# A five-layer graph network on one core: the last layer's sorted rows in two parts, the first streamed while the second is still being scattered

## What was changed

The chunks are split: part 0 is the first CA = 38, part 1 the last CB = 14. The places by source are counted for each part on its own (a second histogram in GAT and in RGCN, read out between two loops), so the messages of part 0 fill the first 128 * 38 * 62 rows of `by_src` in order and those of part 1 the rest.

In GINE all work goes by half chunks of JE = 31 edges, double buffered (`HE`, `EA`, `MSG`). Halves of the chunks 0 to 38 go as before. From chunk 39 on, each engine's order is one half of new messages (`edge_half`) and then three sub-chunks of 31 sorted rows of part 0 (`sum_sub` on DVE, `turn_sub` on PE, `store_sub` on ACT, `load_sub` on SP); chunk 51 has two for each half. That makes 24 groups of one half and three subs, and two groups with two subs: the 76 subs of part 0. PE turns the sorted rows through the identity into four PSUM banks (`WS`), ACT repeats the flags once for all four pieces into `SREP`, DVE writes the running state into column 0 of `WS`, and `SOT` is double buffered. After the last scatter the 28 subs of part 1 follow, while POOL gathers the ends of part 0 into `got_a`; then the ends of part 1 are gathered, and both are added. The nodes stage begins with two operations of DVE over all 98 tiles. In RGCN, ACT repeats the flags once for each chunk (`REP2`) instead of four times.

```diff
+CA = 38
+CB = CH - CA
+JE = J // 2
+JE1 = JE + 1
+NH = -(-JE // SUMS)
+SUBS_A = 2 * CA
+SUBS_B = 2 * CB
+PER_CHUNK = 6
+FULL = SUBS_A // PER_CHUNK
...
+        part_sums = [dram(f"part_sums{k}", (P * n * J, D)) for k, n in enumerate((CA, CB))]
...
+        SR = cut(0, 2, JE1, D + 1)
+        at_so = 2 * JE1 * (D + 1)
+        SO = cut(at_so, 2, JE, D)
+        at_sot = at_so + 2 * JE * D
+        SOT = [cut(at_sot + b * D * JE1, D, JE1) for b in range(2)]
+        at_srep = at_sot + 2 * D * JE1
+        SREP = [cut(at_srep + b * PF * JE1, PF, JE1) for b in range(2)]
...
+        REP2 = [cut(at_rep + b * PF * J1, PF, J1) for b in range(2)]
...
+                    def load_half(i, c0, h):
+                        sp.wait_ge(he_t, i * 8 + (8 * c0 + 4 * h + 4))
+                        sp.dma_start(HE[:, h, 1:JE1].rearrange("p j d -> p (j d)"),
+                                     he[:, span(i * w + (c0 * w + h * w // 2), w // 2)]).then_inc(he_in[h], 16)
+                        sp.wait_ge(edge_sum, i * (2 * NH) + (2 * NH * c0 + NH * h + 1))
+                        sp.dma_start(EA[:, h].rearrange("p j d -> p (j d)"),
+                                     ea[:, span(i * w + (c0 * w + h * w // 2), w // 2)]).then_inc(ea_in[h], 16)
+                    def load_sub(i, per, n0):
+                        part = part_of(n0)
+                        first = n0 - SUBS_A * part
+                        v = JE * (D + 1)
+                        b = n0 % 2
+                        sp.wait_ge(scanned, i * (4 * per) + (4 * n0 + 4))
+                        sp.dma_start(SR[:, b, 1:JE1].rearrange("p j f -> p (j f)"),
+                                     sorted_rows(part).rearrange("p j f -> p (j f)")[:, span(i * (per * v) + first * v, v)]).then_inc(sr_in[b], 16)
...
+                    load_before(0)
+                    with sp.Fori(0, FULL) as i:
+                        for h in range(2):
+                            load_half(i, CA + 1, h)
+                            for k in range(PER_CHUNK // 2):
+                                load_sub(i, PER_CHUNK, PER_CHUNK // 2 * h + k)
+                    for h in range(2):
+                        load_half(0, CH - 1, h)
+                        for k in range(2):
+                            load_sub(0, 0, FULL * PER_CHUNK + 2 * h + k)
+                    load_before(1)
+                    with sp.Fori(0, SUBS_B // 2) as i:
+                        for k in range(2):
+                            load_sub(i, 2, SUBS_A + k)
...
+                    def scatter_half(i, h):
+                        pool.wait_ge(idx_ready, i * 2 + ((CH + 2) * len(SUMMED) + h + 1))
+                        pool.sem_inc(chunk_begun, 1)
+                        for j in range(JE):
+                            if j % SUMS == 0:
+                                pool.wait_ge(xs_ready, i * (2 * NH) + (NH * h + j // SUMS + 3))
+                                pool.sem_inc(chunk_begun, 1)
+                            pool.indirect_dma_start(
+                                out=by_src, out_offset=bass.IndirectOffsetOnAxis(ap=idx[:, h, j:j + 1], axis=0),
+                                in_=MSG[:, h, j, :], in_offset=None).then_inc(scat[h], 16)
...
+                    with pool.Fori(0, CA) as i:
+                        for h in range(2):
+                            scatter_half(i, h)
+                    count_rows(0)
+                    with pool.Fori(CA, CH) as i:
+                        for h in range(2):
+                            scatter_half(i, h)
                     for b in range(2):
-                        pool.wait_ge(scat[b], 16 * J * (CH // 2))
-                    pool.iota(src8[:, 0:EPP].bitcast(F32), pattern=[[1, EPP]], base=-1, channel_multiplier=0,
-                              allow_small_or_imprecise_dtypes=True).then_inc(consts, 1)
-                    with pool.Fori(0, CH // 2) as i:
-                        for b in range(2):
-                            pool.wait_ge(flag_in, i * 2 + (b + 1))
-                            pool.sem_inc(chunk_begun, 1)
-                            pool.tensor_copy(SREP[:, b].rearrange("p (f j) -> p f j", j=J1)[:, :, 1:J1],
-                                             bc(cont[:, bass.ds(i * (2 * J) + b * J, J)], 1, D)).then_inc(srep_in, 1)
+                        pool.wait_ge(so_out[b], 16 * CA + 16)
+                    pool.wait_ge(tail, GINE + 1)
+                    count_rows(1)
+                    gather_ends(l, GINE, part_sums[0], got_a, end_i)
                     for b in range(2):
-                        pool.wait_ge(so_out[b], 16 * (CH // 2) + 16)
-                    pool.wait_ge(tail, l + 1)
-                    gather_ends(l)
+                        pool.wait_ge(so_out[b], 16 * CH + 16)
+                    pool.wait_ge(tail, GINE + 2)
+                    gather_ends(l, GINE + 1, part_sums[1], got[GINE], start_i)
...
+                            act.copy(REP2[1 - b][:, :, 1:J1],
+                                     bc(cont[:, bass.ds(i * (2 * J) + (b + 1) * J, J)], 1, PF)).then_inc(r_rep, 1)
...
+            def edge_half(i, c0, h, first=False):
+                act.wait_ge(xs_scan, i * 8 + (8 * c0 + 4 * h + 4))
+                act.copy(REPH[:, :, 1:JE1], bc(cont[:, span(i * J + (c0 * J + h * JE), JE)], 1, PF))
+                act.wait_ge(he_in[h], i * 16 + (16 * c0 + 16))
+                act.wait_ge(he_carry, i * 2 + (2 * c0 + h + 1))
+                for q in range(PIECES):
+                    if q >= 2:
+                        act.wait_ge(xs_scan, i * 8 + (8 * c0 + 4 * h + 4 + q - 1))
+                    act.copy(WE[q % 2].rearrange("p (f j) -> p f j", f=PF),
+                             HE[:, h, :, piece(q)].rearrange("p j f -> p f j")).then_inc(he_t, 1)
+                if not first:
+                    act.wait_ge(scat[h], i * (16 * JE) + 16 * JE * c0)
+                for k in range(NH):
+                    j0, j1 = SUMS * k, min(SUMS * (k + 1), JE)
+                    act.wait_ge(edge_sum, i * (2 * NH) + (2 * NH * c0 + NH * h + k + 6))
+                    act.activation(MSG[:, h, j0:j1, 0:D],
+                                   ps[:, 2 + k % 2, 0:(j1 - j0) * D].rearrange("p (j d) -> p j d", d=D),
+                                   ACT.Relu).then_inc(xs_ready, 1)
+            def repeat_flags(i, per, n0):
+                b = n0 % 2
+                act.wait_ge(flag_in, i * per + (n0 + 1))
+                act.wait_ge(scanned, i * (4 * per) + (4 * n0 + 4))
+                act.copy(SREP[b][:, :, 1:JE1], bc(cont[:, span(i * (per * JE) + n0 * JE, JE)], 1, PF)).then_inc(srep_in, 1)
+            def store_sub(i, per, n0, more=True):
+                b = n0 % 2
+                part = part_of(n0)
+                half = 2 * PF
+                for g in range(2):
+                    act.wait_ge(scanned, i * (4 * per) + (4 * n0 + 8 + 2 * g + 2))
+                    if g == 0:
+                        act.wait_ge(so_out[b], i * (8 * per) + (16 * (n0 // 2) + 16))
+                    act.copy(SO[:, b, :, half * g:half * (g + 1)],
+                             SOT[b][:, half * g:half * (g + 1), 1:JE1].rearrange("p f j -> p j f")).then_inc(so_copied, 1)
+                    if g == 0 and more:
+                        repeat_flags(i, per, n0 + 1)
+                act.wait_ge(so_copied, i * (2 * per) + (2 * n0 + 6))
+                first = (n0 - SUBS_A * part) * JE
+                act.dma_start(part_sums[part].rearrange("(p j) f -> p j f", p=P)[:, span(i * (per * JE) + first, JE), :],
...
+                    def turn_sub(i, per, n0):
+                        b = n0 % 2
+                        pe.wait_ge(sr_in[b], i * (8 * per) + (16 * (n0 // 2) + 16))
+                        for q in range(PIECES):
+                            pe.wait_ge(scanned, i * (4 * per) + (4 * n0 + 4 + q + 1))
+                            pe.matmul(WS[:, piece(q), 1:JE1], ident[:, :],
+                                      SR[:, b, 1:JE1, piece(q)].rearrange("p j f -> p f j"),
+                                      start=True, stop=True).then_inc(turned, 1)
...
+            def edge_half(i, c0, h, first=False):
+                at = i * J + (c0 * J + h * JE)
+                dve.wait_ge(edge_sum, i * (2 * NH) + (2 * NH * c0 + NH * h + NH + 1))
+                for q in range(PIECES):
+                    dve.wait_ge(he_t, i * 8 + (8 * c0 + 4 * h + 8 + q + 1))
+                    dve.tensor_tensor_scan(XS[:, piece(q), :].rearrange("p f j -> p (f j)"),
+                                           REPH.rearrange("p f j -> p (f j)"), WE[q % 2], 0.0,
+                                           ALU.mult, ALU.add).then_inc(xs_scan, 1)
+                dve.wait_ge(xs_scan, i * 8 + (8 * c0 + 4 * h + 8))
+                dve.tensor_copy(HE[:, 1 - h, 0, :], XS[:, :, JE]).then_inc(he_carry, 1)
+                if not first:
+                    dve.wait_ge(scat[h], i * (16 * JE) + 16 * JE * c0)
```

(79 more changed lines are left out.)

517 lines of the change are left out of this document (254 added, 263 removed).

## The computation

```python
h = relu(layernorm(x))
message = relu(h[dst] + edge_attr)                      # 412500 x 64
message_reduce = segment_sum(message, src, 12500)       # summed by SOURCE
h2 = (1 + eps) * h + message_reduce
y = relu(layernorm(h2 @ W1 + b1) * ln_g + ln_b) @ W2 + b2
x = x + y
```

## Baseline

| | before |
|---|---|
| median of 3 runs | 22625.53 us (22614.69 to 22635.05) |
| profiled execution, first to last instruction | 22612.4 us |
| POOL busy | 16406.3 us (73%), 17069 instructions |
| DVE busy | 10606.4 us (47%) |
| ACT busy | 5420.1 us (24%) |
| PE busy | 5315.5 us (24%) |
| last layer: scatter stage | 17472 to 21577 us |
| last layer: sorted pass | 21577 to 22348 us |
| last layer: ends and nodes | 22348 to 22612 us |

### One profiled run, no edit

One profiled execution on the slowest core, in us unless ns is written; L12 is line 12 of the kernel. 1 busy time (PEld: TensorE's weight loads), 2 busy tenths in 40 slices (PEclk: granted clock), 3 DMA queues, 4 the chain that ended last, 5 costly groups with the idle time before them and its releaser, 6 DMA issues.

```text
span 22612.4 us, 178140 instructions
## 1 busy us (share of the span) xinstructions
PE 5315.5 (24%) x30665; PEld 3877.6 (17%) x30665; DVE 10606.4 (47%) x9483; ACT 5420.1 (24%) x4707; POOL 16406.3 (73%) x17069
## 2 busy tenths in 40 slices
PE   2000000020000001222222266666662222222201
PEld 1000000010000001222222255555552000000001
DVE  2444444324444443566666568888884111111166
ACT  1222222222222221111111132222221211121175
POOL 6777777677777776777777667777776777777733
PEclk9999999999999999666666655555555666666655
DMA  6323232232323222222222232222222222222164
GB/s 200 81 77 83 77 83 77 78 98 77 83 76 81 78 77 46 62 65 60 60 65 60 60 93 60 59 64 59 64 59 62 84 76 77 77 79 81 66 237 161
DMA packets 847877, 1844.16 MB, mean 82 GB/s; under 512 B 426633, under 2 KB 461157, under 8 KB 792777
## 3 DMA queue, kind: packets, MB, share of 16 engines
q0 software_dynamic: 544128, 569.36, 13.0%
q10 hardware_dynamic: 88736, 721.35, 8.1%
q1 hardware_dynamic: 214441, 548.67, 7.1%
HBM read 1007.48 MB, written 929.23 MB: 86 GB/s over the span
## 4 chain that ended last, share of the span: by engine, by line
POOL 67%; issue 24%; PE 3%; DVE 2%; DMA 2%; ACT 1%; ACTq 0%; POOLq 0%; SPq 0%; DVEq 0%
POOL region L682 53%; POOL by_src L772 12%; DMA region<-by_src 1%; POOL q_rel L743 1%; PE ps L1201 1%; PE ps L1240 1%; ACT region L1033 1%; PE ps L1203 1%; DVE region L1575 1%; ACT ps L1041 0%; POOL h_edge L755 0%; PE ps L1242 0%; DVE region L1604 0%; POOL q_one L743 0%; ACTq L828 0%
## 5 line engine op out<-in xcount | busy, mean ns | idle before, releaser
L682 POOL DMA_INDIRECT region<-table,idx x12688 | 11973.6, 944 | 3936.9 <-issue 3875.9
L772 POOL DMA_INDIRECT by_src<-region,idx x3224 | 3122.5, 969 | 1008.0 <-issue 1000.7
L1985 DVE TENSOR_TENSOR region<-ps,region 128x248 f32<-128x248 f32 (+1 forms) x156 | 74.5, 477 | 3897.5 <-DMA region<-table,idx 3897.5
L1249 PE MATMUL ps<-ident,region 128*68 128x128 f32 (+1 forms) x3 | 1.3, 444 | 7982.3 <-DVE region L2048 7982.3
L1804 DVE TENSOR_TENSOR region<-ps,region 128x2048 bf16<-128x2048 f32 x833 | 1846.0, 2216 | 18.2 <-DVE region L1798 8.2
L899 ACT COPY region<-region 128x4216 f32<-128x4216 f32 (+1 forms) x156 | 1182.2, 7578 | 2477.3 <-DVE region L2031 2477.3
L1145 PE MATMUL ps<-region 98*128 98x128 f32 x6448 | 1658.4, 438 | 323.6 <-DVEq L1870 192.8
L1570 DVE CAST region<-src 128x62 f32 (+1 forms) x52 | 11.6, 224 | 3462.6 <-DMA by_src<-region,idx 3462.4
L1240 PE MATMUL ps<-region,ident 128*128 128x512 f32 (+1 forms) x832 | 809.4, 1062 | 3142.0 <-DVE region L1575 3142.0
L1145 PEld LDWEIGHTS ps<-region 98*128 98x128 f32 x6448 | 1456.5, 330 | 410.9 <-DVEq L1870 269.7
L1941 DVE TENSOR_TENSOR_SCAN region<-region,ps 128x1008 f32<-128x1008 f32 x624 | 1382.9, 2244 | 10.7
(11 more groups left out here) (294 smaller groups left out, 16200.9 us busy)
## 6 DMA issues: line engine op xcount, KB each, us to landing
sums<-region ACTq DMA_DIRECT2D x104, 2232.0 KB
row_list<-table SPq DMA_DIRECT2D x13312, 0.3 KB
sums<-region ACTq DMA_DIRECT2D x104, 1984.0 KB, 11.0
region<-table,idx POOLq DMA_INDIRECT x12688
row_list<-table SPq DMA_DIRECT2D x6656, 0.3 KB
row_list<-table SPq DMA_DIRECT2D x6656, 0.2 KB
sums<-region ACTq DMA_DIRECT2D x52, 2046.0 KB
region<-by_src SPq DMA_DIRECT2D x52, 2015.0 KB, 9.5
```

What stands on the lines that cost most here:

```text
L682: pool.indirect_dma_start(out=to, out_offset=None, in_=table, in_offset=bass.IndirectOffsetOnAxis(ap=index, axis=0)).then_inc(s, 16)
L772: pool.indirect_dma_start(out=by_src, out_offset=bass.IndirectOffsetOnAxis(ap=idx[:, b, j:j + 1], axis=0), in_=MSG[:, b, j, :], in_offset= ...
```

## Forecast, written ahead of the run

The prediction took POOL to bound the scatter stage and a load-and-scan loop the sorted pass. Terms -511 + 205 - 11 + 7 + 3 = -307 us; 22612 - 307 + 13 = 22318 us, range 22095 to 22455.

## On the chip

Faster: a run takes 1.2% less time than it did.

The changed kernel takes 22355.53 us (median of 4 runs, 22350.18 to 22357.84), the kernel before 22624.18 us measured beside it (4 runs, 22614.69 to 22635.05). The ratio is 0.9881, 95% interval 0.9867 to 0.9895: 1.2% faster. The prediction was 22318 us with a range of 22095 to 22455; it lies 37.5 us under the measurement.

The account below looks back on a forecast made before the run.

Parts of the forecast that it names:

- Step 1: Sorted pass behind the scatter: only part 1's 28 subs remain, 262 us in place of 772.5, a gain of 511 us.
- Step 2: Scatter stage: part 0's subs under the last 13 chunks take 49.5 us a group against POOL's 39.5, losing 205 us.
- 72.5 + 25 P: Scatter's last 14 chunks: predicted end in us, P being the time of a group, against 1105 for POOL alone.
- wholly hidden: Rival for the overlapped scatter: P at or under 41.3 us, the 205 us not lost, total 22113 us; chance 0.20.
- Step 3: Start of the last layer: the first half needs half the load, copies and scans, 11 us less.
- Step 4: Nodes stage: DVE's multiply and add over 6272 numbers cost 7 us on the path, bounds 0 and 14.2.
- Step 5: GAT and RGCN: second histogram and a stop between PE's loops cost 3 us, bounds 0 to 10.
- slower: Rival for the overlapped scatter: both exposed loads land 15 us after issue, P = 66.4, total 22741 us; chance 0.09.
- no change: Rival for the overlapped scatter: both exposed loads take 12.2 us, P = 60.8, total about 22600 us; chance 0.04.

Follow-up runs that it names:

- kernel 4: The change with the overlap alone undone: all 104 halves scattered first, then 76 subs of part 0, then 28 of part 1; 22640.3 us, ratio 1.0007.
- kernel 2: The change with PE turning a group's first sub ahead of the edge sums instead of behind them; 22093.2 us, ratio 0.9766.
- kernel 3: The change with both a group's first sub load ahead of `HE` and `EA` and its turning ahead of the edge sums; 22091.4 us, ratio 0.9765.
- kernel 1: The change with the load of a group's first sub issued ahead of the next half's `HE` and `EA`; 22253.3 us, ratio 0.9837.
- kernel 8: Kernel 6 with turning shared: PE turns three pieces of a sub, ACT the fourth; 22076.3 us, ratio 0.9758.
- kernel 9: Kernel 6 with SP's next load waiting only for a sub's rows to be turned, not for its second scans; 22078.2 us, ratio 0.9759.
- kernel 10: Kernel 8 with the next load issued when a sub's rows are turned, as in kernel 9; 22072.2 us, ratio 0.9757.
- kernel 12: Kernel 10 with ACT spreading the next sub's flags ahead of its second store copy; 22048.2 us, ratio 0.9746.
- Kernel 6: Kernel 3 with the next sub's flags compared behind the second scan pair and part 0's mask product ahead of the `h_back` wait; 22078.7 us, ratio 0.9760.

## Review

### Why the prediction was right, and where its terms were off

*Step 1, part 1 alone: right in kind, 16 us too small.* Predicted 511, measured 527.5. The loop is the one that was forecast: a load lands, DVE makes the flags and runs two scans, and the next load goes out. Both its terms came out a little smaller. From landing to the next issue are 3.2 us, not 3.5, and a load lands after 5.0 to 5.3 us, not 5.5, so a sub takes 8.2 us in the mean (8.0 to 8.6) and not 9.0. That is 21 us over 27 subs, of which the first sub and the end took 5 back:

```profile
21901.45 0.21 DVE L1704 TENSOR_TENSOR cont<-region 128x31 f32 x1 [1.64 <-DMA region<-by_src]
...
21902.10 2.33 DVE L1721 TENSOR_TENSOR_SCAN region<-region,ps 128x512 f32<-128x512 f32 x2
...
21904.61 8.59 SPq L654 DMA_DIRECT2D region<-by_src  x2
...
21909.88 7.33 PE L1341 MATMUL ps<-region,ident 128*128 128x496 f32 x8 [1.14 <-DMA region<-by_src]
21909.90 0.21 DVE L1704 TENSOR_TENSOR cont<-region 128x31 f32 x1 [1.86 <-DMA region<-by_src]
```

PE's turning lies beneath it, as forecast, but closely: 7.33 us of 8.2. That small pieces are slower by themselves was right, at half the price foreseen: in kernel 4 two subs take 16.2 us where a chunk took 14.7, and 18 were forecast.

*Step 2, part 0 under the scatter: the mechanism held, the term was mis-sized.* Predicted a group of 49.5 us and a loss of 205; measured 52.05 in the mean and 268. The term that was mis-sized is the landing of the load behind `HE` and `EA`: 7.6 us in the sum (38.6 to 46.2), 10.4 in the mean of the trace. These 2.8 us are the whole excess of the group, 2.55 us. It was priced by the bytes in the queue; the load came out nearer to what `HE` showed before (12.2), which had been kept as a bound. The formula for the scatter held: 72.5 + 25 P - 1105 gives 269 at P = 52.05, for 268 measured. The rival "wholly hidden" is what kernels 2 and 3 are: with sub a turned first the same work fits under POOL. The prediction named the order ("sub a's turning stands behind them in PE's order") in its chain, but not that this order alone makes the loss.

*Step 3, the start:* predicted 11 us less, measured 8.2. *Step 4, the nodes:* predicted +7, measured +10.1, inside the bounds of 0 and 14.2. *Step 5, GAT and RGCN:* predicted +3, measured -0.1 up to the first operation of DVE behind RGCN's last scatters (17443.95 and 17443.86): the cover hides all of it.

The errors of steps 1 and 2 have opposite signs, -16 and +63, and the small ones add 3: together 49 us. The profiled execution was thought to lie 13 us under the median, and in the changed kernel lies 0.6 under it; 49 less these 12 is the 37 us between forecast and result. That the total lies so near is in part luck: the largest single error is 63 us, and two others took 28 of it away.

The rivals: *slower* and *no change* needed each of the two loads of a group to land 12 us or more after issue; neither did: they took 10.4 and 5.4 in the mean.

### What to carry to other kernels

When two chains share engines that work in a fixed order, put the piece that is ready first at the head of that order. Here one loop's turning stood behind the other's sums, and that cost 264 us, half of the 527.5 that the overlap had taken off the stretch behind the scatter. Time the overlapped group as a chain through every engine's order, and not by busy shares, which had room here (PE 0.61, DVE 0.39 of the time from 20400 to 21820 us). Take the time of a group from many groups: the one shown above is 0.8 us longer than the mean, its late load 1.1 us, and the expectation of kernel 1, which took both from it, was some 50 us off. And when an engine's wait is removed and nothing moves, look for the next link of the same loop: kernels 8, 9 and 10 each shortened a real link and gained 2 to 3 us, and kernel 12, which only swaps two copies in ACT's order, gained 25.

### What the hardware showed

A gather of POOL, 0.94 us otherwise, takes 6.4 us when DVE multiplies or adds 128x6272 numbers from two operands in SBUF (`region<-region`) at the same time, and ends 0.8 us after DVE. Two such gathers are 10.9 us longer than they would be, which is about the 10.1 us of step 4 (no run took both away). The row that the prediction had for this showed 2.71 us, beside an operation of 2.02:

```profile
22094.87 6.68 DVE L1854 TENSOR_TENSOR region<-region 128x6272 f32<-128x6272 f32 x1
22096.01 6.35 POOL L748 DMA_INDIRECT region<-part_sums,start_i  x1 [0.30 <-issue]
22101.58 6.75 DVE L1856 SCALAR_TENSOR_TENSOR region<-region,eps 128x6272 f32<-128x6272 f32 x1
22102.67 6.48 POOL L748 DMA_INDIRECT region<-part_sums,start_i  x1 [0.30 <-issue]
```

The Trainium skill (SBUF — State Buffer, SBUF: two separate sides) says that the port pair which VectorE and GpSimd share is locked for the whole of a VectorE instruction with two SBUF inputs, against a GpSimd operation that reads SBUF; the trace agrees, with gathers of 6.35 and 6.48 us against instructions of 6.68 and 6.75. Kernel 6 moved the first product 10 us earlier, and the small scatter of POOL ahead of the gathers met it there, so only 2 us were gained:

```profile
21850.93 6.68 DVE L1855 TENSOR_TENSOR region<-region 128x6272 f32<-128x6272 f32 x1
...
21851.29 7.18 POOL L755 DMA_INDIRECT part_sums<-region,fix_i  x1 [2.10 <-DVE region L1684]
```

TensorE's granted clock in the sorted pass was 0.50, its level of 1.2 GHz, while PE had no work there. In part 1 of the change, where PE is busy 207 of 245 us, it was 0.79, a stretch partly at either level; in part 1 of kernel 9, 21650 to 21780 us, it was 1.00, that is 2.4 GHz; and with ACT turning it stayed at 0.50 in the same stretch. Eight turning records took 7.33 us in the stretch at 0.79 as in the one at 1.00, so the higher clock gave nothing back there.
